# Combine weights by a DRAM row broadcast and GpSimd products, in place of a selector matmul, in a macaron transformer block

## The chip, the cores and the metric

One Trainium2 chip, one core. The metric is device time in microseconds of one execution. Three runs of the kernel before gave 747.24, 749.63 and 751.25 us.

## The reference, cut to what matters

A feed-forward stage, an attention stage and the same feed-forward stage again, on x of 1024 tokens by 256. Each feed-forward stage is a mixture of 8 experts of 176 hidden units, of which each token uses its best 2, and a shared expert of 176:

```python
def _expert(xt, w1, w2, w3, cw=None):
    h = silu(xt @ w1.T) * (xt @ w3.T)
    if cw is not None:
        h = cw[:, None] * h
    return h @ w2.T
scores = sqrt(softplus(xt @ gate_w.T))
_, idx = top_k(scores + gate_b, 2)
cw = einsum('tk,tke->te', take_along_axis(scores, idx, axis=1), one_hot(idx, E))
y = sum over e of _expert(xt, w1[e], w2[e], w3[e], cw[:, e])
z = _expert(xt, sw1, sw2, sw3)
x = x + 0.5 * (y + z)          # before and after x = x + attention(layernorm(x))
```

Attention has 16 heads of 128 and an ALiBi bias. `xt` is the normalised x.

## The kernel before, in words

The kernel is written engine by engine with semaphores; each engine runs its own list in the order written. Program order: `ffn(0)`, 16 heads (`run_heads`), `ffn(1)`. Everything below is about `ffn`.

The hidden units of all experts and the shared one are 1584 rows, cut into 13 tiles of 128 (JT). Tiles 0 to 10 belong to the 8 experts (JR = 1408 rows) and need a combine weight for each row and token; tiles 11 and 12 are shared. Tokens are worked in two halves of 512 columns. So there are 26 units (one tile, one half): units 0 and 1 shared, 2 to 23 weighted, 24 and 25 shared. For a unit d:

- TensorE `up`: eight matmuls of 512 columns into an A bank and a B bank (L1037);
- ScalarE: silu of the A bank into `ff_s` (L539); VectorE `gate`: B bank times `ff_s` into `ff_m` (L746);
- weighted units only: TensorE `spread` multiplies a one-hot matrix `expert_of` (which row belongs to which expert) with `cwT`, so that a PSUM bank holds the weight of each row and token (L1073); VectorE `weigh`: that bank times `ff_m` into `ff_h` (L827);
- ScalarE `hi`: rounding to fp32r, `hT_hi` (L530); VectorE `lo`: the rest, `hT_lo` (L834);
- TensorE `back`: eight matmuls of 256 columns with `down`, accumulated in banks 6 and 7 (L1085); after a half VectorE `add_half` adds them to x (L842).

The loop runs over steps. In step s TensorE does `up` of unit s, `spread` of unit s-4 and `back` of unit s-6; ScalarE silu of s and `hi` of s-5 (weighted); VectorE `gate` of s, `weigh` of s-4 and `lo` of s-5. After step 25 there are no `up` products and the rest drains. `ff_h` has two buffers, `hT_hi` and `hT_lo` three, `ff_m` and `ff_s` five. The A banks are 0, 1 and 6, the B banks 2, 3 and 7, but banks 6 and 7 are used only once, for unit 2; banks 4 and 5 (G_BANK) hold the spread weights.

Ahead of it the routing runs in small VectorE and ScalarE steps (counted by `s_rt_dve`) up to the weights of each token and expert, which are copied into zeroed rows `cw_rows`. In step 4 TensorE `combine_rows` transposes them in eight pieces (L1045), ScalarE copies them (L548) and VectorE adds the low part (`combine_lo`, L817), which gives `cwT`. GpSimd builds `expert_of` at the start (L381 to L394) and SP copies it to other partitions (L327). GpSimd has otherwise one job in `ffn(0)` after its start: the weight split of L415. SP issues all DMAs.

```python
def spread(g, half, jt):
    ...
    pe.matmul(ps[:, G_BANK + w % 2, :], expert_of[:, jt * P:(jt + 1) * P],
              cwT[:, half * HT:(half + 1) * HT], start=True, stop=True).then_inc(s_g, 1)
```

Of the kernel before, what the change touches and what calls it, by code (L numbers as in the profile page):

```python
# [33 lines left out]
def macaron_kernel(nc, x_in, w_qkv, w_proj, q_w, k_w, y_w, gate_w, gate_b, w_up_a, w_up_b, w_down, out):  # L34
# [26 lines left out]
    with ExitStack() as ctx:  # L61
        def sb(name, shape, dt=F32):
            return ctx.enter_context(nc.sbuf_tensor(name, shape, dt))
# [44 lines left out]
        expert_of = sb("expert_of", [P, JR], F32R)  # L108
# [3 lines left out]
        cwT = qT_hi[:, 0, :]  # L112
# [10 lines left out]
        cw_rows = sq[:, :, :].rearrange("p a (r e) -> p (a r) e", e=P)  # L123
        expert_f = flat[:, 0:T]
# [41 lines left out]
        A_BANKS, B_BANKS, G_BANK, ACC_BANK = (0, 1, 6), (2, 3, 7), 4, 6  # L166
# [14 lines left out]
        s_expert = sem("s_expert")  # L181
# [4 lines left out]
        s_cwzero = sem("s_cwzero")  # L186
        s_escratch, s_eof, s_dist, s_cast_d = sem("s_escratch"), sem("s_eof"), sem("s_dist"), sem("s_cast_d")
# [7 lines left out]
        s_rt_act, s_cwhi = sem("s_rt_act"), sem("s_cwhi")  # L195
# [9 lines left out]
        s_rt_dve, s_cwT = sem("s_rt_dve"), sem("s_cwT")  # L205
# [6 lines left out]
        s_a, s_b, s_g, s_down = sem("s_a"), sem("s_b"), sem("s_g"), sem("s_down")  # L212
# [3 lines left out]
        RT_DVE, RT_ACT = 22, 5  # L216
# [32 lines left out]
        def ab_slot(u):  # L249

            return u if u < 3 else (u + 1) % 2

        def ab_before(u):

            return u - 3 if u < 5 else u - 2
# [51 lines left out]
        def _(sp):  # L307
# [18 lines left out]
            sp.wait_ge(s_eof, 2)  # L326
            sp.dma_start(expert_of[32:32 + E, :].bitcast(F32), expert_of[0:E, :].bitcast(F32)).then_inc(s_expert, 16)  # L327
# [11 lines left out]
            for n in range(2):  # L339
                load_w(n, n)  # L340
                load_wp(n, n)
            for n in (2, 3):
                load_w(n, n % 2)
# [8 lines left out]
            load_down_tail()  # L352
            for half in range(2):
# [7 lines left out]
        def _(pool):  # L361
# [16 lines left out]
            def clear_combine_rows(f):  # L378

                need(pool, s_qkss, 2 * H * f)  # L380
                pool.memset(cw_rows[:, :, :], 0.0).then_inc(s_cwzero, 1)  # L381

            clear_combine_rows(0)


            for n, lo in enumerate(range(0, JR, T)):
                k = min(T, JR - lo)
                need(pool, s_eof, n)
                pool.memset(expert_f[:, 0:k], 1.0).then_inc(s_escratch, 1)
                pool.wait_ge(s_escratch, 2 * n + 1)  # L390
                pool.affine_select(out=expert_f[:, 0:k], in_=expert_f[:, 0:k], compare_op=ALU.is_ge, fill=0.0,
                                   base=lo, pattern=[[1, k]], channel_multiplier=-INTER).then_inc(s_escratch, 1)
                pool.wait_ge(s_escratch, 2 * n + 2)
                pool.affine_select(out=expert_of[:, lo:lo + k], in_=expert_f[:, 0:k], compare_op=ALU.is_ge, fill=0.0,  # L394
                                   base=INTER - 1 - lo, pattern=[[-1, k]], channel_multiplier=INTER).then_inc(s_eof, 1)
# [33 lines left out]

            split_w(0, 0)  # L430
            step_t = slope_step[:, :]
# [32 lines left out]
            clear_combine_rows(1)  # L464
            pool.wait_ge(s_scored, TB * H)
            pool.wait_ge(s_in_d, 64)
            pool.tensor_copy(down[:, :, :], stage_d[:, :, :]).then_inc(s_cast_d, 1)


        @block.scalar  # L470
        def _(act):
# [34 lines left out]
            def ffn(f):  # L506
# [25 lines left out]
                for step in range(2 * JT + LAG):  # L532
                    g = 2 * JT * f + step
                    if step < 2 * JT:
                        if g == 0:
                            act.wait_ge(s_eof, 2)
                        act.wait_ge(s_a, g + 1)
                        need(act, s_m, g - SRING + 1)
                        act.activation(ff_s[:, g % SRING, :], ps[:, A_BANKS[ab_slot(step)], :], ACT.Silu).then_inc(s_silu, 1)  # L539
                    d = step - LAG  # L540
                    if d >= 1 and weighted(d - 1):
                        hi(d - 1)
                    if d >= 0 and d < 2 * JT and not weighted(d):
                        hi(d)
                    if d == 0:
                        for half in range(2):
                            act.wait_ge(s_cwtr, 2 * f + half + 1)
                            act.activation(cwT[:, half_columns(half)], ps[:, G_BANK + half, :], ACT.Copy)\  # L548
                                .then_inc(s_cwhi, 1)
                    if f == 0 and step == JT:  # L550
                        split_w(0, 0, 0)
                    if f == 0 and step == 2 * JT - 1:

                        act.preload_act_table_set("natural_log_exp_and_others")
                        norm_factors(2)
                        row_shifts(2)
                    if f == 0 and step in (2 * JT, 2 * JT + 1):
                        k = 2 * (step - 2 * JT)
                        normalise(2, (k, k + 1))
                    if f == 0 and step == 2 * JT + 3:  # L560
                        stream_hi(2)
# [130 lines left out]
        def _(dve):  # L692
# [41 lines left out]
            def ffn(f):  # L734
# [68 lines left out]
                step(dve.scalar_tensor_tensor(r["cw"], r["rank"], 2.0, r["s"], ALU.is_lt, ALU.mult))  # L803
                dve.wait_ge(s_cwzero, f + 1)
                cw = R["cw"][:, :].rearrange("p (b e) -> p b e", b=TB)
                dve.tensor_copy(cw_rows[:, :, 0:E], cw)
                step(dve.tensor_copy(cw_rows[:, :, 32:32 + E], cw), wait=False)
# [3 lines left out]

                def combine_lo():

                    for half in range(2):
                        dve.wait_ge(s_cwhi, 2 * f + half + 1)
                        low = cwT[32:64, half_columns(half)]
                        dve.tensor_tensor(low, ps[32:64, G_BANK + half, :], low.bitcast(F32), ALU.subtract)\  # L817
                            .then_inc(s_cwT, 1)

                def weigh(d):  # L820

                    g = 2 * JT * f + d
                    w = weighted_before(f, d)
                    dve.wait_ge(s_m, g + 1)
                    dve.wait_ge(s_g, w + 1)
                    need(dve, s_hlo, g - 1)
                    dve.tensor_tensor(ff_h[:, w % 2, :], ps[:, G_BANK + w % 2, :], ff_m[:, g % SRING, :], ALU.mult)\  # L827
                        .then_inc(s_h, 1)
# [16 lines left out]
                for step_ in range(LAG, 2 * JT + LAG):  # L845
# [3 lines left out]
                    if weighted(d):  # L849
                        weigh(d)  # L850
# [4 lines left out]
                    if d == 0:  # L855
                        combine_lo()
# [9 lines left out]
            dve.wait_ge(s_const, 3)  # L866
# [140 lines left out]
        def _(pe):  # L1007
            pe.wait_ge(s_const, 3)
# [11 lines left out]
            def ffn(f):  # L1020
# [20 lines left out]
                def combine_rows():  # L1041

                    pe.wait_ge(s_rt_dve, RT_DVE * (f + 1))
                    for tb in range(TB):
                        last = pe.transpose(ps[:, G_BANK + tb // HB, (tb % HB) * P:(tb % HB + 1) * P],  # L1045
                                            cw_rows[:, tb, :], ident[:, :])
                        if tb % HB == HB - 1:
                            last.then_inc(s_cwtr, 1)
                    pe.wait_ge(s_expert, 16)

                def up(g, half, jt):
# [3 lines left out]
                    if u >= 3:  # L1055
                        pe.wait_ge(s_silu, 2 * JT * f + ab_before(u) + 1)
# [4 lines left out]
                    if u >= 3:  # L1061
                        pe.wait_ge(s_m, 2 * JT * f + ab_before(u) + 1)
                    product(B_BANKS[ab_slot(u)], up_b, jt, half).then_inc(s_b, 1)

                def spread(g, half, jt):

                    first = weighted_before(f, 0)
                    w = weighted_before(f, g - 2 * JT * f)
                    if w - first < 2:
                        pe.wait_ge(s_cwT, 2 * f + w - first + 1)  # L1070
                    else:
                        pe.wait_ge(s_h, w - 1)
                    pe.matmul(ps[:, G_BANK + w % 2, :], expert_of[:, jt * P:(jt + 1) * P],  # L1073
                              cwT[:, half * HT:(half + 1) * HT], start=True, stop=True).then_inc(s_g, 1)

                def back(g, half, jt):
                    if jt == TILES[0][0] and half == 0:
                        pe.wait_ge(s_cast_d, f + 1)
                    if jt == TILES[1][0] and half:
                        pe.wait_ge(s_acc, 4 * f + 2)  # L1080
# [11 lines left out]
                for step in range(2 * JT + LAG):  # L1092
# [5 lines left out]
                    if d >= 0 and weighted(d):  # L1098
                        spread(*units[d])
# [200 lines left out]
```

## Time and profile before

| what | value |
|---|---|
| median of 3 runs | 749.63 us (747.24 to 751.25) |
| span of the profiled execution | 750.6 us |
| its time beside the span | none is given apart from the three runs' |
| TensorE busy | 708.4 us, 94% |
| VectorE, ScalarE, GpSimd busy | 66%, 61%, 33% |
| mean granted TensorE clock | 0.978 |
| bytes moved by DMA | 14.24 MB, 19 GB/s |

Times are in microseconds from the start of the span unless marked ns. The first feed-forward stage's up products begin at 19.4 us and its last back products end at about 106.6; the second's lie between 663.6 and about 745.7. PE is TensorE, DVE VectorE, ACT ScalarE, POOL GpSimd, SPq SyncE's queue. Matmuls are pipelined, so one can start before the one ahead of it ends.

### The profile page before, as it was taken

How to read it: one execution, taken by the hardware profiler on the slowest of the kernel's cores; microseconds unless marked ns; L12 is line 12 of the kernel's file. 1: busy time of each engine (PE TensorE's matmuls, PEld its weight loads, DVE VectorE, ACT ScalarE, POOL GpSimd, SP SyncE). 2: the span in 40 equal slices, each digit the busy share in tenths (PEclk: the TensorE clock that was granted, in tenths of full speed). 3: DMA queues.
4: the chain of work that ended last, by engine and by line, in shares of the span. 5: the costliest groups of instructions: out<-in, count | busy, mean ns of one | idle time of the engine just before them, and what ended most of it. 6: DMA issues, size and time to landing. Idle time of an engine off the chain costs nothing.

```text
span 750.6 us, 14007 instructions
## 1 busy us (share of the span) xinstructions
PE 708.4 (94%) x4748; PEld 660.6 (88%) x4748; DVE 494.5 (66%) x1168; ACT 459.4 (61%) x1024; POOL 249.6 (33%) x156
## 2 busy tenths in 40 slices
PE   3899987999999999999999999999999999689997
PEld 2688876889999999999999999999999998668886
DVE  6856774466675756758485675847667585676665
ACT  5433364576686767767677676767768674544332
POOL 6300005345443533535344444534534330200000
PEclk9999997899999999999999999999999998999999
DMA  6100000000010000000000000000000000100000
GB/s 193 55 1 21 1 1 21 1 22 8 22 29 9 21 7 21 7 28 21 7 21 7 21 24 11 21 7 21 7 1 6 9 1 0 45 1 1 1 29 28
DMA packets 11392, 14.24 MB, mean 19 GB/s; under 512 B 1528, under 2 KB 8792, under 8 KB 11360
## 3 DMA queue, kind: packets, MB, share of 16 engines
q1 hardware_dynamic: 11360, 13.82, 6.0%
q8 instruction: 19, 0.31, 0.2%
q14 instruction: 13, 0.11, 0.1%
HBM read 12.72 MB, written 1.05 MB: 18 GB/s over the span
## 4 chain that ended last, share of the span: by engine, by line
PE 84%; DVE 8%; ACT 4%; issue 2%; POOL 1%; DMA 0%; DVEq 0%; ACTq 0%
PE ps L1140 18%; PE ps L1172 13%; PE ps L1121 13%; PE ps L1037 11%; PE ps L1150 8%; PE ps L1085 6%; PE ps L1214 5%; PE ps L1195 4%; PE ps L1186 4%; PE ps L1073 1%; DVE srow L723 1%; DVE bn L707 1%; DVE pT_lo L834 1%; DVE pT_lo L903 1%; DVE x L947 1%
## 5 line engine op out<-in xcount | busy, mean ns | idle before, releaser
L903 DVE TENSOR_TENSOR pT_lo<-ps,pT_hi 128x512 fp32r<-128x512 f32 (+1 forms) x192 | 101.7, 550 | 95.4 <-ACT pT_hi L598 95.4
L422 POOL TENSOR_TENSOR sq<-qkv 128x1024 f32<-128x1024 f32 x32 | 60.6, 1894 | 208.0 <-ACT qkv L592 208.0
L585 ACT ACTIVATE srow<-srow,neg_max 128x128 f32<-128x128 f32 (+7 forms) x128 | 98.9, 773 | 33.1 <-DVE neg_max L892 33.0
L592 ACT ACTIVATE qkv<-ps 128x384 f32<-128x384 f32 x128 | 62.5, 488 | 91.7 <-PE ps L1140 89.7
L1121 PE MATMUL ps<-kT,qT_hi 128*128 128x512 f32 (+3 forms) x384 | 111.2, 371 | 3.9 <-DVE qT_lo L908 2.8
L892 DVE CUSTOM_DVE_ANT_0 srow<-ps,alibi 128x128 f32<-128x128 f32 (+7 forms) x128 | 96.2, 752 | 6.7 <-issue 6.5
L598 ACT ACTIVATE pT_hi<-ps 128x512 fp32r<-128x512 f32 (+1 forms) x192 | 86.4, 485 | 11.1 <-PE ps L1150 10.2
L1140 PE MATMUL ps<-w_hi,xT_hi 128*128 128x384 f32 x256 | 90.7, 354 | 1.4 <-DVE xT_lo L731 1.4
L1172 PE MATMUL ps<-pT_hi,v_hi 128*128 128x256 f32 x320 | 90.0, 281 | 1.5 <-DVE pT_lo L903 1.5
L1172 PE MATMUL ps<-pT_lo,v_hi 128*128 128x256 f32 x320 | 90.0, 281 | 0.0
L1172 PE MATMUL ps<-pT_hi,v_lo 128*128 128x256 f32 x320 | 89.9, 281 | 0.0
L1140 PE MATMUL ps<-w_lo,xT_hi 128*128 128x384 f32 x256 | 87.8, 343 | 0.0
L1140 PE MATMUL ps<-w_hi,xT_lo 128*128 128x384 f32 x256 | 87.6, 342 | 0.0
L1150 PE MATMUL ps<-ident,srow 128*128 128x128 f32 x576 | 86.6, 278 | 0.5 <-DVE pT_lo L903 0.4
L428 POOL TENSOR_TENSOR qkv<-qkv,qk_r 128x1024 f32<-128x1024 f32 x32 | 60.8, 1899 | 77.5 <-ACT qk_r L612 77.5
L539 ACT ACTIVATE qkv<-ps 128x512 f32<-128x512 f32 x52 | 30.6, 597 | 80.3 <-PE ps L1037 80.3
L1121 PEld LDWEIGHTS ps<-kT,qT_hi 128*128 128x128 f32 x384 | 64.2, 194 | 11.2 <-DVE qT_lo L908 3.6
L1150 PEld LDWEIGHTS ps<-ident,srow 128*128 128x128 f32 x576 | 67.9, 144 | 3.0 <-issue 0.7
L1121 PE MATMUL ps<-kT,qT_lo 128*128 128x512 f32 (+1 forms) x192 | 67.4, 351 | 0.0
L746 DVE TENSOR_TENSOR srow<-ps,qkv 128x512 f32<-128x512 f32 x52 | 35.7, 691 | 41.5 <-PE ps L1037 40.5
L1172 PEld LDWEIGHTS ps<-pT_hi,v_hi 128*128 128x128 f32 x320 | 61.0, 191 | 1.8 <-DVE pT_lo L903 1.7
L1172 PEld LDWEIGHTS ps<-pT_lo,v_hi 128*128 128x128 f32 x320 | 61.0, 191 | 0.0
(150 smaller groups left out, 1733.9 us busy)
## 6 DMA issues: line engine op xcount, KB each, us to landing
raw<-w_qkv SPq DMA_DIRECT2D x16, 384.0 KB, 3.0
raw<-w_proj SPq DMA_DIRECT2D x16, 128.0 KB, 2.0
raw<-w_down SPq DMA_DIRECT2D x2, 768.0 KB, 6.5
x<-x_in SPq DMA_DIRECT2D x2, 512.0 KB, 4.0
out<-x SPq DMA_DIRECT2D x2, 512.0 KB, 2.9
srow<-w_up_a SPq DMA_DIRECT2D x1, 792.0 KB, 5.1
alibi<-w_up_b SPq DMA_DIRECT2D x1, 792.0 KB, 6.7
raw<-w_down SPq DMA_DIRECT2D x2, 24.0 KB, 6.6
```

Source lines behind the costliest of these rows:

```text
L422: pool.tensor_tensor(sq[:, :, :], qk, qk, ALU.mult).then_inc(s_sq, 1)
L428: pool.tensor_tensor(qk, qk, r, ALU.mult).then_inc(s_qkn, 1)
L585: act.activation(row, row, ACT.Exp, bias=neg_max[:, par, t:t + 1], scale=-1.0, accum_out=row_sum[:, par, t:t + 1]).then_inc(s_exp, 1)
L592: act.activation(qkv[:, tb, :], ps[:, M_BANK + tb % 2, 0:3 * D], ACT.Copy).then_inc(s_row, 1)
L598: act.activation(pair_part(pT_hi, t, b0, nb), chunk_bank(t, c, nb), ACT.Copy).then_inc(s_pthi, 1)
L892: dve.tensor_tensor_reduce(out=srow[:, P * ROW_AT[t]:P * ROW_AT[t] + k], in0=scores[:, 0:k], in1=alibi[:, par, T - k:T], scale=1.0, scalar ...
L903: dve.tensor_tensor(pair_part(pT_lo, t, b0, nb), chunk_bank(t, c, nb), pair_part(pT_hi, t, b0, nb).bitcast(F32), ALU.subtract).then_inc(s_ ...
L1037: last = pe.matmul(ps[:, bank, :], weights[:, c, jt * P:(jt + 1) * P], part[:, c, half * HT:(half + 1) * HT], start=n == 0, stop=n == 3)
L1121: last = pe.matmul(scores[:, k], a[:, par, q], b[:, par, k], start=n == 0, stop=n == 2)
L1140: last = pe.matmul(ps[:, M_BANK + tb % 2, 0:3 * D], a[:, c, tb * P:(tb + 1) * P], b[:, c, :], start=m == 0, stop=m == last_of)
L1150: last = pe.transpose(ps[:, PT_BANK + (FIRST[t] + c) % 2, b * P:(b + 1) * P], srow[:, (ROW_AT[t] + b0 + b) * P:(ROW_AT[t] + b0 + b + 1) * ...
L1172: last = pe.matmul(out_, a[:, par, s, :], b[:, PAIR_AT[u] + s, first:], start=s == 0 and m == 0, stop=s == blocks - 1 and m == 2, skip_gro ...
```

## The change

1. `cwT`, `expert_of`, `cw_rows`, the spread matmuls and `combine_lo` go. VectorE writes the weights of a token into `cw_col` (64 columns, expert by block); TensorE transposes it once; ScalarE copies 64x128 into `cw_row`.
2. SP writes `cw_row` to a DRAM tensor `cw_dram` of 8 experts by 1024 tokens, waits for it, and reads it back as 11 tiles `spread[jt]` of 128x512: each row of a tile is the weight row of its expert, so a tile takes one or two DMAs (`spans`), 18 in all. For the second half the same tiles are loaded again, each after its product of the first half. The tiles lie in `qT_hi`, `qT_lo` and `v_hi`.
3. `weigh` runs on GpSimd, `spread[jt]` times `ff_m`, both in SBUF. GpSimd's weight split stands between its two halves.
4. The banks 4 and 5 become third A and B banks used by every third unit; G_BANK becomes 6.

```diff
-        A_BANKS, B_BANKS, G_BANK, ACC_BANK = (0, 1, 6), (2, 3, 7), 4, 6
+        A_BANKS, B_BANKS, G_BANK, ACC_BANK = (0, 1, 4), (2, 3, 5), 6, 6
...
-            return u if u < 3 else (u + 1) % 2
+            return u % 3
+        def spans(jt):
+            cuts = [jt * P, *(j for j in range(INTER, JR, INTER) if jt * P < j < (jt + 1) * P), (jt + 1) * P]
+            return [(j // INTER, j - jt * P, k - jt * P) for j, k in zip(cuts, cuts[1:])]
...
+            def spread_weights(f):
+                sp.wait_ge(s_cwrow, f + 1)
+                sp.dma_start(cw_dram[f, :, :].rearrange("e (b t) -> (e b) t", t=P), cw_row[:, :]).then_inc(s_cwout, 16)
+                sp.wait_ge(s_cwout, 16 * (f + 1))
+                for half in range(2):
+                    for jt in range(JR // P):
+                        if half:
+                            sp.wait_ge(s_h, WEIGHTED * f + jt + 1)
+                        for e, first, end in spans(jt):
+                            row = cw_dram[f, e:e + 1, half_columns(half)]
+                            sp.dma_start(spread[jt][first:end, :], row.to_broadcast([end - first, HT]))\
+                                .then_inc(s_spread[jt], 16)
...
+            def weigh(f, half):
+                for jt in range(JR // P):
+                    w = WEIGHTED * f + half * (JR // P) + jt
+                    g = 2 * JT * f + SHARED + half * (JR // P) + jt
+                    pool.wait_ge(s_m, g + 1)
+                    pool.wait_ge(s_spread[jt], 16 * len(spans(jt)) * (2 * f + half + 1))
+                    need(pool, s_hlo, g - 1)
+                    pool.tensor_tensor(ff_h[:, w % 2, :], spread[jt], ff_m[:, g % SRING, :], ALU.mult).then_inc(s_h, 1)
+            weigh(0, 0)
             split_w(0, 0)
+            weigh(0, 1)
...
-                        for half in range(2):
-                            act.wait_ge(s_cwtr, 2 * f + half + 1)
-                            act.activation(cwT[:, half_columns(half)], ps[:, G_BANK + half, :], ACT.Copy)\
-                                .then_inc(s_cwhi, 1)
+                        act.wait_ge(s_cwtr, f + 1)
+                        act.activation(cw_row[:, :], ps[0:TB * E, G_BANK, 0:P], ACT.Copy).then_inc(s_cwrow, 1)
...
-                    if weighted(d):
-                        weigh(d)
...
-                    if d == 0:
-                        combine_lo()
...
-                    if d >= 0 and weighted(d):
-                        spread(*units[d])
```

TensorE, around step 4 and step 8 of `ffn(0)`. Before, with eight transposes and a selector matmul ahead of each weighted unit's back products (`expert_of` times `cwT`, which lies in qT_hi):

```order
L1045 MATMUL ps<-ident,sq 128x128 [waits s_rt_dve]
L1045 MATMUL ps<-ident,sq 128x128 x7
L1037 MATMUL ps<-xT_hi,up_a 128x512 [waits s_silu,s_expert]
...
L1037 MATMUL ps<-xT_lo,up_b 128x512
L1073 MATMUL ps<-qT_hi,expert_of 128x512 [waits s_h]
L1085 MATMUL ps<-kT,pT_hi 128x256 [waits s_hlo]
L1085 MATMUL ps<-kT,pT_lo 128x256
```

and now:

```order
L1030 MATMUL ps<-ident,cw_col 128x128 [waits s_rt_dve]
L1023 MATMUL ps<-xT_hi,up_a 128x512 [waits s_silu]
...
L1023 MATMUL ps<-xT_lo,up_b 128x512
L1056 MATMUL ps<-kT,pT_hi 128x256 [waits s_hlo,s_cwrow,s_cast_d]
L1056 MATMUL ps<-kT,pT_lo 128x256
```

Seven transposes and the matmul of each weighted unit are gone; the first back group waits for the copy of the weights.

VectorE, one steady step before (gate, weigh, lo):

```order
L746 TENSOR_TENSOR srow<-ps,qkv 128x512 [waits s_h,s_b,s_silu]
L827 TENSOR_TENSOR sq<-ps,srow 128x512 [waits s_hlo,s_g,s_m]
L834 TENSOR_TENSOR pT_lo<-sq,pT_hi 128x512 [waits s_hhi]
```

GpSimd now, the whole of `ffn(0)` after its start (qT_hi, qT_lo and v_hi are the spread tiles, srow is `ff_m`, sq is `ff_h`):

```order
L411 TENSOR_SCALAR alibi<-alibi 128x1024
L412 TENSOR_SCALAR alibi<-alibi 128x1024
L438 TENSOR_TENSOR sq<-qT_hi,srow 128x512 x4
L438 TENSOR_TENSOR sq<-qT_lo,srow 128x512 x4
L438 TENSOR_TENSOR sq<-v_hi,srow 128x512 x3
L416 TENSOR_TENSOR w_lo<-raw,w_hi 128x768
```

The product left VectorE's step, which is now gate and lo, and stands 11 times ahead of GpSimd's weight split and 11 times behind it.

## Rows read from the trace of the kernel before

**Rows 1.** The page: busy us of each engine, share of the span, instructions
```profile
PE 708.4 (94%) x4748; PEld 660.6 (88%) x4748; DVE 494.5 (66%) x1168; ACT 459.4 (61%) x1024; POOL 249.6 (33%) x156
```

**Rows 2.** Waits of TensorE, 19 to 105 us: us in total, times, longest
```profile
PE ps L1037 <- ACT qkv L539: 2.8, 1, 2.8
PE ps L1085 <- DVE pT_lo L834: 2.0, 4, 0.8
```

**Rows 3.** Waits of TensorE, 655 to 750 us
```profile
PE ps L1037 <- ACT qkv L539: 1.2, 1, 1.2
PE ps L1085 <- DVE pT_lo L834: 0.9, 2, 0.6
```

**Rows 4.** Chain of waits in order of time, first stage: start, us, what
```profile
54.20 1.84 PE ps L1037 x8
56.27 0.95 PE ps L1085 x8
57.22 1.85 PE ps L1037 x8
```

**Rows 5.** Groups by line, 0 to 115 us: busy us, mean ns, idle before
```profile
L539 ACT ACTIVATE qkv<-ps 128x512 f32<-128x512 f32 x26 | 15.3, 597 | 40.8 <-PE ps L1037 40.8
L827 DVE TENSOR_TENSOR sq<-ps,srow 128x512 f32<-128x512 f32 x22 | 15.0, 681 | 0.3
L530 ACT ACTIVATE pT_hi<-sq 128x512 fp32r<-128x512 f32 x22 | 13.7, 621 | 0.0
...
L1073 PE MATMUL ps<-qT_hi,expert_of 128*128 128x512 f32 x22 | 8.6, 389 | 0.0
```

**Rows 6.** Timeline, transposes of both stages: start, us, engine, line, operation, idle before
```profile
33.23 1.04 PE L1045 MATMUL ps<-ident,sq 128*128 128x128 f32 x8
34.02 0.48 PE L1037 MATMUL ps<-xT_hi,up_a 128*128 128x512 f32 x1
...
674.55 1.09 PE L1045 MATMUL ps<-ident,sq 128*128 128x128 f32 x8
```

**Rows 7.** Timeline, drains of both stages
```profile
98.11 0.39 PE L1085 MATMUL ps<-kT,pT_hi 128*128 128x256 f32 x1 [0.63 <-DVE pT_lo L834]
...
737.64 0.68 DVE L827 TENSOR_TENSOR sq<-ps,srow 128x512 f32<-128x512 f32 x1
...
738.98 0.39 PE L1085 MATMUL ps<-kT,pT_hi 128*128 128x256 f32 x1 [0.63 <-DVE pT_lo L834]
```

**Rows 8.** Groups of GpSimd, whole span
```profile
L422 POOL TENSOR_TENSOR sq<-qkv 128x1024 f32<-128x1024 f32 x32 | 60.6, 1894 | 208.0 <-ACT qkv L592 208.0
...
L445 POOL TENSOR_TENSOR wp_lo<-raw,wp_hi 128x256 fp32r<-128x256 f32 x16 | 11.8, 739 | 27.2 <-ACT wp_hi L671 27.2
```

**Rows 9.** Timeline, GpSimd's split beside VectorE's low part
```profile
60.12 1.86 POOL L415 TENSOR_TENSOR w_lo<-raw,w_hi 128x768 fp32r<-128x768 f32 x1 [33.70 <-ACT w_hi L566]
60.36 2.17 DVE L834 TENSOR_TENSOR pT_lo<-sq,pT_hi 128x512 fp32r<-128x512 f32 x1
...
62.58 0.38 PE L1085 MATMUL ps<-kT,pT_hi 128*128 128x256 f32 x1 [0.28 <-DVE pT_lo L834]
```

**Rows 10.** DMA issues (KB each, median us to landing), and one issue on SP
```profile
raw<-w_qkv SPq DMA_DIRECT2D x16, 384.0 KB, 3.0
raw<-w_proj SPq DMA_DIRECT2D x16, 128.0 KB, 2.0
raw<-w_down SPq DMA_DIRECT2D x2, 768.0 KB, 6.5
...
raw<-w_down SPq DMA_DIRECT2D x2, 24.0 KB, 6.6
...
17.98 0.43 SPq L335 DMA_DIRECT2D raw<-w_proj  x1
```

**Rows 11.** Timeline, ScalarE's high part of unit 0
```profile
33.00 0.62 ACT L530 ACTIVATE pT_hi<-srow 128x512 fp32r<-128x512 f32 x1
```

More of the change, by code:

```diff
@@ L180, in macaron_kernel @@
         s_wp = [sem(f"s_wp{i}") for i in range(2)]
-        s_expert = sem("s_expert")
+        s_cwout = sem("s_cwout")
+        s_spread = [sem(f"s_spread{i}") for i in range(JR // P)]
         s_out = sem("s_out")
@@ L341, in _ @@
                 load_wp(n, n)
+            spread_weights(0)
             for n in (2, 3):
@@ L352, in _ @@
             load_down_tail()
+            spread_weights(1)
             for half in range(2):
@@ L376, in _ @@
             pool.memset(stage_d[:, JT - 1, :], 0.0).then_inc(s_zeroed, 1)
[L378 to L395, printed above, removed]
+            pool.memset(cw_col[:, TB * E:P], 0.0).then_inc(s_const, 1)
             pool.wait_ge(s_in_b, 16)
@@ L467, in _ @@
             pool.tensor_copy(down[:, :, :], stage_d[:, :, :]).then_inc(s_cast_d, 1)
+            for half in range(2):
+                weigh(1, half)
         @block.scalar
@@ L802, in ffn @@
                 step(dve.tensor_reduce(r["rank"], gt[:, :, :], AX_X, ALU.add))
[L803 to L807, printed above, removed]
+                by_expert = cw_col[:, 0:TB * E].rearrange("p (e b) -> p b e", b=TB)
+                step(dve.scalar_tensor_tensor(by_expert, R["rank"][:, :].rearrange("p (b e) -> p b e", b=TB), 2.0,
+                                              R["s"][:, :].rearrange("p (b e) -> p b e", b=TB), ALU.is_lt, ALU.mult),
+                     wait=False)
                 assert steps[0] == RT_DVE * (f + 1)
@@ L810, in ffn @@
                 gate(3)
[L812 to L828, printed above, removed]
                 def lo(d):
@@ L864, in ffn @@
                 add_half(1)
-            dve.wait_ge(s_const, 3)
+            dve.wait_ge(s_const, 4)
             for m in range(2):
@@ L1007, in _ @@
         def _(pe):
-            pe.wait_ge(s_const, 3)
+            pe.wait_ge(s_const, 4)
             def transpose_stream(m):
@@ L1043, in combine_rows @@
                     pe.wait_ge(s_rt_dve, RT_DVE * (f + 1))
[L1044 to L1049, printed above, removed]
+                    pe.transpose(ps[:, G_BANK, 0:P], cw_col[:, :], ident[:, :]).then_inc(s_cwtr, 1)
                 def up(g, half, jt):
@@ L1061, in up @@
                     if u >= 3:
-                        pe.wait_ge(s_m, 2 * JT * f + ab_before(u) + 1)
+                        pe.wait_ge(s_m, 2 * JT * f + u - 2)
                     product(B_BANKS[ab_slot(u)], up_b, jt, half).then_inc(s_b, 1)
[L1065 to L1074, printed above, removed]
                 def back(g, half, jt):
@@ L1078, in back @@
                         pe.wait_ge(s_cast_d, f + 1)
+                        pe.wait_ge(s_cwrow, f + 1)
                     if jt == TILES[1][0] and half:
```

31 lines of the change are left out of this document (13 added, 18 removed).

## The prediction

> **What bounds the kernel now.** I read the page's shares first: the reader is to see TensorE at 94%, VectorE at 66%, ScalarE at 61% and GpSimd at 33% [rows 1]. Shares are averages over stages, and the change touches only the two feed-forward stages (19 to 107 us and 663 to 746 us), so I read next what TensorE waits for in each. In the first it waits 2.8 us once for ScalarE and 2.0 us in four pieces for VectorE's low parts [rows 2]; in the second 1.2 and 0.9 us [rows 3]. In some 85 us that is nothing: TensorE is the bound of the steady stretch of both.
>
> The chain of waits shows what one step of that stretch costs: eight up matmuls of 1.84 us, eight back matmuls of 0.95 us, and the next step's first up matmul 3.02 us after this one's (54.20 to 57.22) [rows 4]. The sum leaves 0.23 us (54.20 + 1.84 = 56.04, the back group starts at 56.27). In that hole stands the selector matmul of L1073; its group shows 22 of them and no idle time ahead of them [rows 5]. So one selector matmul costs the bound engine 0.23 us, not the 389 ns of its record: matmuls are pipelined.
>
> **Selector matmuls removed.** There are 22 in each stage, those of units 2 to 23, each four steps after its up products. 19 of them (steps 6 to 24) stand ahead of the last up group in a stretch in which TensorE never rests: 19 x 0.23 = 4.4 us a stage, 8.7 in all. The last three stand in the drain behind the last up group, where TensorE waits for the low parts: 0.63 us at 98.11 and 0.63 at 738.98 [rows 7]. They free nothing there, and I count none of them.
>
> **Transposes.** Eight become one. The eight begin at 33.23 and the next up matmul at 34.02; in the second stage they cost 1.09 us with the hand-over [rows 6]. Seven eighths of 0.8 us is 0.7; twice, 1.4 us. VectorE's two small copies of the weights go too; TensorE takes the transposes up in program order right behind an up group, so I price them at nothing.
>
> **Weighting moved to GpSimd.** VectorE loses 22 multiplications of 681 ns a stage [rows 5]; it was not the bound in the steady stretch, so I count nothing for them there. In the drain of the second stage VectorE runs the weighting at 737.64 between its gate and the low part, and TensorE waits for that low part until 738.98 [rows 7]. Without the weighting this low part comes 0.6 us earlier; what follows (GpSimd's slower product, then high part, then low part, with two buffers) gives part of it back, and I take 0.4 us. In the first stage's drain ScalarE's table load and norm factors set the pace: nothing. GpSimd did nothing like this here, so the price is bounded: an f32 product of 1024 columns takes 1894 ns, one of 256 columns (with a cast) 739 ns [rows 8]. 512 columns lie a third of the way: 1.12 us, ends 0.74 and 1.89. In a step of 2.79 us GpSimd has room, since it starts unit d as soon as the low part of unit d-2 is done, two steps ahead of ScalarE's need. Its only other job in the first stage, the weight split, moves behind 11 products; heads need it only 40 us later.
>
> GpSimd and VectorE do disturb each other, though. The low part at 60.36, which reads two SBUF tiles, takes 2.17 us instead of 0.68 beside GpSimd's split of 60.12 to 61.98, and TensorE then stands 0.28 us at 62.58 [rows 9]. The Trainium skill says why in "SBUF — State Buffer", section on who interferes with whom: a VectorE instruction with two SBUF inputs and a GpSimd instruction that reads SBUF exclude each other for a whole instruction; the trace agrees, since the low part ends 0.55 us after the split does. Here it can cost a low part up to 1.12 us. After an up group ends, VectorE needs 0.6 (gate) + 1.12 + 0.7 = 2.4 us and TensorE asks for that low part 2.79 us after: still covered. The 0.28 us stall should go, as VectorE has one job fewer in that step: -0.3 us. The Trainium skill, "GPSIMD Engine Reference", § 4.1 Engine selection, speaks against this move: elementwise work with two inputs is about twice as slow there. By it a product would take about 1.4 us (twice 681 ns), and the sum would stand, because the step has room.
>
> **Weights by DRAM.** The new path is: ScalarE's 64x128 copy, a transfer out, a transfer in (128 copies of one 2 KB row, 256 KB a tile), GpSimd's product, high part, low part, back matmuls. The first one has nothing ahead of it to hide behind but TensorE's program order. Clock it in the first stage. ScalarE ends the high part of unit 0 at 33.62 [rows 11], the copy at about 33.9. A 128 KB load lands 2.0 us after issue and one of 384 KB after 3.0 [rows 10]: out 2.0, in 2.5, 0.3 for hand-overs, so the tile is there at 38.7; product 39.8, high part (0.62) 40.4, low part (0.68) 41.1. TensorE meanwhile does four up groups and two back groups from about 33.4: 33.4 + 4 x 1.84 + 2 x 0.95 = 42.7. The margin is 1.6 us, so I take 0, and the same in the second stage. The nearest rows on the far side are the 24 KB and 768 KB loads of a crowded queue, 6.6 and 6.5 us [rows 10]: two such would stall 7 us a stage, which I keep as the far end.
>
> Issuing: SP's own rows are 0.43 us [rows 10], 18 broadcasts for 11 tiles, so 0.7 us a tile against 2.79 us of step. The second half's 18 wait one by one for GpSimd to free the tile and are needed 11 units later: hidden. Queued behind them on SP is only the loading of the third head's weights, later by some 6 us and needed 50 us after that.
>
> **Buffers.** Up banks go from two in steady use to three. TensorE waits for none of them after its one wait for the first silu, which ScalarE's table load sets [rows 2, 3] and which stays: nothing. The selector's build on GpSimd and its small transfer at the start end before up products begin: nothing.
>
> **Sum.** 8.7 + 1.4 + 0.4 + 0.3 = 10.8 us. The profiled execution has a span of 750.6 us, 1.0 above the median of 749.63, so the span goes to 739.8 and the median to **738.8 us** (-1.4%). What a measurement of this kernel tells from no change is about 0.5%, 3.7 us.
>
> **Rivals.**
> - Late first tile (742.5 us). If both transfers take 3 to 4 us, margin 1.6 us is overrun by some 1.8 us, twice: +3.7. For it: small loads and crowded ones took longer here. Against: the queue is empty at that time. 12%.
> - No gain (748.5 us). A product near the far end of 1.89 us that falls on a low part each time gives VectorE 0.6 + 1.7 + 0.7 = 3.0 us a step, and TensorE's step stays about 3.02. For it: the 2.17 us row. Against: the product starts when a low part has just ended and VectorE then waits for TensorE. That the selector matmuls were free anyway belongs here; the 0.23 us hole speaks against it. 8%.
> - Slower: the broadcast is too slow. TensorE's step eats a tile in 2.79 us, 44 tiles; the change turns to a loss where a tile takes over 2.79 + 10.8 / 44 = 3.04 us on the DMA engines. The slowest big load is 768 KB in 6.5 us [rows 10], which for 256 KB is 2.2 us; if reading one row 128 times halves that rate, 4.3 us: 44 x 1.5 = 66 us more, 805 us. For it: no row shows a repeated source. Against: twice as slow as anything seen. 12%. The Trainium skill, "DMA: Bandwidth & Descriptors", § Latency and other measured facts, has reads whose streams fall on the same channels at half rate, 103 GB/s, which is an estimate of 2.5 us a tile; by it the forecast would hold narrowly, and no run here shows it yet.
>
> **Numbers.** The forecast has 68%. Its own range is 736 (all 44 slots pay, 10.1 us, and some more at the hand-overs) to 741; late tiles reach 746. Faster is forecast plus late tiles less a little, 0.79; same 0.08; slower 0.13. The range 735.5 to 747 leaves out the slow broadcast and most of no gain.
>
> **What would show it.** Right: back groups followed by up groups at steps of 2.79 us; no L1073 group; GpSimd with 44 products near 1.1 us; TensorE's waits in both stages no longer than now; broadcasts landing in 2 to 3 us; heads' stretch unchanged. Wrong: TensorE waiting for low parts with GpSimd's product late behind a DMA (one long wait: first tile; a wait in every step: rate), low parts of over 1.5 us in every step, or a step still at 3.02 us.

## The result, and the profile after

The changed kernel takes 738.64 us (median of 4 runs, 737.48 to 741.37), the one before 749.06 us in the same comparison (4 runs, 747.24 to 751.25): ratio 0.9857, 95% interval 0.9823 to 0.9892. The forecast was 738.8 us. The profiled execution took 739.14 us with a span of 737.4 us, 13.2 less than the 750.6 before.

The page of the changed kernel: busy us, share of the span and instructions of each engine; the granted TensorE clock in 40 slices; the DMA traffic; and two of the DMA issues with the median us to landing.

```profile
PE 693.9 (94%) x4690; PEld 649.2 (88%) x4690; DVE 466.8 (63%) x1116; ACT 457.8 (62%) x1022; POOL 300.8 (41%) x193
PEclk9999987999999999999999999999999999989999
DMA packets 18321, 25.81 MB, mean 35 GB/s; under 512 B 2704, under 2 KB 10096, under 8 KB 18288
...
qT_hi<-cw_dram SPq DMA_DIRECT2D x8, 256.0 KB, 5.8
...
qT_lo<-cw_dram SPq DMA_DIRECT2D x4, 256.0 KB, 3.9
```

Against [rows 1], TensorE lost 58 matmuls (44 selectors, 14 transposes), VectorE 27.7 us, and GpSimd gained 51.2. DMA moved 11.6 MB more than before, which is 44 tiles of 256 KB.

The chain of waits of the changed kernel in the first stage (start, us, what), to be held against [rows 4]:

```profile
54.38 1.84 PE ps L1023 x8
56.23 0.95 PE ps L1056 x8
57.18 1.84 PE ps L1023 x8
```

The hole of 0.23 us is gone: 54.38 + 1.84 + 0.01 is 56.23, and a step takes 2.80 us instead of 3.02. What TensorE waits for in the first stage and its drain, 19 to 105 us (us in total, times, longest), shows the price, where [rows 2] has 2.0 us in four pieces for the low parts:

```profile
PE ps L1056 <- DVE pT_lo L824: 2.9, 3, 1.6
PE ps L1023 <- ACT qkv L550: 2.8, 1, 2.8
```

The spans can be cut at three marks of each stage that both kernels have: the start of its first up matmul, the start of the matmul behind its last up matmul (here the drain begins), and the start of the add to x at the end of its drain. Before and after are profiled twice each (the second pair are runs s10 and s9 below). All in us:

| stretch | before | after | before again | after again | forecast of the change |
|---|---|---|---|---|---|
| start | 19.37 | 18.89 | 19.30 | 19.56 | 0 |
| stage 1 | 76.55 | 70.82 | 75.27 | 70.42 | -5.4 |
| drain 1 | 10.94 | 12.83 | 10.95 | 13.02 | 0 |
| heads, to the next up matmul | 556.70 | 552.90 | 556.62 | 554.25 | 0 |
| stage 2 | 73.22 | 68.04 | 73.23 | 67.98 | -5.1 |
| drain 2 | 9.21 | 9.26 | 9.21 | 9.26 | -0.4 |
| tail | 4.65 | 4.68 | 4.65 | 4.67 | 0 |
| span | 750.6 | 737.4 | 749.2 | 739.2 | |

The two stages give -5.7 and -5.2 in the first pair, 10.9 us together, and -4.9 and -5.2 in the second, 10.1, where 10.4 were forecast. The pairs differ in stage 1, where a stretch at half clock lies at 20 us in one of the four profiles and at 28 in the others (see the last section). Two stretches moved that the forecast held still: drain 1 is 1.9 to 2.1 us longer, the heads 2.4 to 3.8 us shorter.

**The first tile.** The timeline of the changed kernel, the whole path of the first weights (start, us, engine, line, what, idle before and what ended it):

```profile
33.03 0.27 ACT L558 ACTIVATE cw_row<-ps 64x128 f32<-64x128 f32 x1
33.33 0.51 SPq L334 DMA_DIRECT2D cw_dram<-cw_row  x1
35.16 3.58 SPq L342 DMA_DIRECT2D qT_hi<-cw_dram  x6
38.30 2.71 POOL L438 TENSOR_TENSOR sq<-qT_hi,srow 128x512 f32<-128x512 f32 x2 [12.37 <-DMA qT_hi<-cw_dram]
39.62 0.64 ACT L543 ACTIVATE pT_hi<-sq 128x512 fp32r<-128x512 f32 x1 [0.44 <-POOL sq L438]
40.33 1.23 DVE L824 TENSOR_TENSOR pT_lo<-sq,pT_hi 128x512 fp32r<-128x512 f32 x1
```

The way out takes 1.8 us (33.33 to 35.16), the way in 3.1 with its hand-over (to 38.30), the product 1.3. The low part takes 1.23 us instead of 0.68, since it runs beside GpSimd's second product (39.72 to 41.01), and ends at 41.56. TensorE starts that back group at 42.10, so the margin is 0.5 us. In the second stage the same path starts at 666.89, and the way in takes 4.0 us (668.68 to the product at 672.65); the low part ends at 675.74 and the back group starts at 675.80, some 0.15 us later than the steps alone would bring it.

**The rate.** Windows of the changed kernel while the first half's tiles load (stretch, us; busy us and count of PE, PEld, DVE, ACT, POOL; granted clock; share of the DMA engines; GB/s):

```profile
41.00:43.00 2.00, 2.00 (x14) 1.79 (x13) 1.21 (x3) 1.12 (x2) 1.28 (x2) 1.00 0.88 273
...
51.00:55.00 4.00, 4.00 (x25) 3.54 (x25) 2.31 (x4) 1.12 (x2) 1.31 (x2) 1.00 1.00 227
```

The DMA engines are full here, at 227 to 273 GB/s: 256 KB (0.262 MB) takes 1.0 to 1.2 us, against the 2.8 us of a step. The median landing of 5.8 us above is a queue that runs ahead of its users, no lateness. The 103 GB/s that the Trainium skill ("DMA: Bandwidth & Descriptors", § Latency and other measured facts) gives for copies whose rows lie 4 or 8 MiB apart, with reads falling on the same channels as an inferred reason, do not show here: repeated reads of one row ran at over twice that.

**Drain 1.** The timeline of the changed kernel, 91 to 99 us:

```profile
91.30 0.39 PE L1056 MATMUL ps<-kT,pT_hi 128*128 128x256 f32 x1 [0.49 <-DVE pT_lo L824]
...
94.14 0.39 PE L1056 MATMUL ps<-kT,pT_hi 128*128 128x256 f32 x1 [1.62 <-DVE pT_lo L824]
...
94.25 1.29 POOL L438 TENSOR_TENSOR sq<-v_hi,srow 128x512 f32<-128x512 f32 x1 [1.54 <-DVE pT_lo L824]
...
94.90 1.20 DVE L824 TENSOR_TENSOR pT_lo<-sq,pT_hi 128x512 fp32r<-128x512 f32 x1 [0.81 <-ACT pT_hi L543]
...
96.15 0.58 PE L1056 MATMUL ps<-kT,pT_hi 128*128 128x256 f32 x1 [0.79 <-DVE pT_lo L824]
...
96.74 0.41 PE L1056 MATMUL ps<-kT,pT_hi 128*128 128x256 f32 x1
...
98.02 1.61 PE L1002 MATMUL ps<-ident,ysq 128*128 128x128 f32 x8
```

Three waits of 0.49, 1.62 and 0.79 us stand between the back groups; before they were 0.63 [rows 7], 0.79 and 0.28, with a selector matmul run inside each of the first two gaps. Counted from where the drain begins (95.92 us before, 89.70 now), the back group behind the second wait starts at 4.44 us in both kernels: ScalarE's table load and norm factors set it. The next one starts at 5.94 us before and 6.45 now, since the low part of 94.90 takes 1.20 us instead of 0.69 beside the product of 94.25 to 95.54. From 96.15 a back matmul takes 0.41 us instead of 0.28, and the eight transposes 1.61 us instead of 1.04: TensorE is at its lower level (1.2 of 2.4 GHz; the granted clock is 0.50 from 96 to 98 us). In drain 2 nothing was gained, since the last two products now queue behind each other:

```profile
725.20 2.81 POOL L438 TENSOR_TENSOR sq<-v_hi,srow 128x512 f32<-128x512 f32 x2 [1.50 <-DVE pT_lo L824]
...
727.47 1.08 DVE L824 TENSOR_TENSOR pT_lo<-sq,pT_hi 128x512 fp32r<-128x512 f32 x1 [1.85 <-ACT pT_hi L543]
...
728.61 0.39 PE L1056 MATMUL ps<-kT,pT_hi 128*128 128x256 f32 x1 [1.36 <-DVE pT_lo L824]
```

The first product waits for a free one of two `ff_h` buffers, the second runs behind the first, and the low part behind the first runs beside the second.

### The profile page after: what moved, and what is told of

Its sections match the earlier page's. It is cut to its first block, busy times and chain, and to the rows that moved or that the text cites. A ratio compares the mean times of both kernels' runs of the same rounds, so it can differ in the third digit from the quotient of the medians.

```text
span 737.4 us, 13942 instructions
## 1 busy us (share of the span) xinstructions
PE 693.9 (94%) x4690; PEld 649.2 (88%) x4690; DVE 466.8 (63%) x1116; ACT 457.8 (62%) x1022; POOL 300.8 (41%) x193
## 4 chain that ended last, share of the span: by engine, by line
PE 84%; DVE 7%; ACT 5%; issue 2%; POOL 1%; DMA 0%; DVEq 0%; ACTq 0%; POOLq 0%
PE ps L1109 18%; PE ps L1141 14%; PE ps L1090 13%; PE ps L1023 12%; PE ps L1119 8%; PE ps L1056 6%; PE ps L1183 5%; PE ps L1164 4%; PE ps L1155 3%; DVE srow L732 1%; DVE bn L716 1%; PE ps L1002 1%; DVE pT_lo L889 1%; DVE x L933 1%; ACT srow L594 1%
```

## The experiments

Ratios are to the kernel before on the same chip. Stretches are of each run's profiled execution, cut as in the table above.

### s1: the selector matmul twice, in the kernel before

```diff
-                    pe.matmul(ps[:, G_BANK + w % 2, :], expert_of[:, jt * P:(jt + 1) * P],
-                              cwT[:, half * HT:(half + 1) * HT], start=True, stop=True).then_inc(s_g, 1)
+                    for _ in range(2):
+                        last = pe.matmul(ps[:, G_BANK + w % 2, :], expert_of[:, jt * P:(jt + 1) * P],
+                                         cwT[:, half * HT:(half + 1) * HT], start=True, stop=True)
+                    last.then_inc(s_g, 1)
```

> The kernel before, with every selector matmul issued twice into the same bank. Theory (TensorE is the bound and a selector matmul costs 0.23 us of it, 19 of 22 in each stage counted): 38 x 0.23 = 8.7 us slower, 1.2%; the step grows from 3.02 to 3.25 us. Rival (the selector matmul is hidden and the gain came from elsewhere): no change.

757.94 us against 751.61 (ratio 1.0071, 1.0048 to 1.0093). Its chain of waits:

```profile
52.39 1.84 PE ps L1037 x8
54.23 0.45 PE ps L1074 x2
54.69 0.95 PE ps L1087 x8
55.64 1.84 PE ps L1037 x8
```

A step is 3.25 us, one more 0.23 than before. Stage 1 is 80.14 us (+3.6 on 76.55), stage 2 77.28 (+4.1 on 73.22). So each such matmul costs the bound engine 0.23 us, as removed or as added. The whole kernel became 6.3 us slower, less than the 8.7 expected. That VectorE's read of the selector's bank set the old step has no support: in [rows 2] all of TensorE's waits for VectorE in the stage but one of 0.28 us lie in the drain, and s2 below has VectorE do the product without that bank, at the new step.

### s2: the product on VectorE again, weights still by DRAM

```diff
-                    pool.tensor_tensor(ff_h[:, w % 2, :], spread[jt], ff_m[:, g % SRING, :], ALU.mult).then_inc(s_h, 1)
...
+                    dve.tensor_tensor(ff_h[:, w % 2, :], spread[jt], ff_m[:, g % SRING, :], ALU.mult).then_inc(s_h, 1)
```

> The changed kernel, with the 22 products of each stage on VectorE (reading the loaded tiles from SBUF) instead of GpSimd. Theory: the place of the product is worth nothing in the steady stretch, step stays 2.79 us; in the drains the port collisions and GpSimd's longer product go, so 1 to 2.5 us faster than the changed kernel in all (about 737). Rival (GpSimd's relief of VectorE is what pays): slower than the changed kernel, 741 to 745, with a step above 2.79 us.

743.15 us against 751.61 (0.9894, 0.9872 to 0.9917), which is 3.5 us above the changed design of s3 on the same chip. The step is still 2.79 us, stages 1 and 2 take 71.51 and 68.37 us (0.7 and 0.3 more than after), drain 1 is back at 10.95 and the heads are at 556.24. My expectation missed: it named 737. What the stages lose stands in the timeline of s2 beside GpSimd's weight split, which [rows 9] show for the kernel before:

```profile
56.26 2.03 POOL L416 TENSOR_TENSOR w_lo<-raw,w_hi 128x768 fp32r<-128x768 f32 x1 [29.84 <-ACT w_hi L562]
56.51 2.33 DVE L820 TENSOR_TENSOR pT_lo<-sq,pT_hi 128x512 fp32r<-128x512 f32 x1
...
58.90 0.39 PE L1054 MATMUL ps<-kT,pT_hi 128*128 128x256 f32 x1 [0.90 <-DVE pT_lo L820]
```

The collision of low part and split now costs TensorE 0.90 us, where it was 0.28, and in each stage it waits 0.4 us for VectorE's add to x. The changed kernel has none of these waits. In s2 the half clock of stage 1 lies at 19 us; the four profiles of the changed order that have it there too (s5, s6, s7 and s12, at 19.5 to 20.5 us) have stages 1 of 69.5 to 70.1 us, 1.4 to 2.0 less than s2. So the steady step can be served by either engine, but the product on GpSimd is worth some 2 us in the two stages, and it costs 1.9 in drain 1. Heads aside, the two nearly cancel; the heads are taken up in s9 to s12.

### s3: two up banks instead of three

```diff
-            return u % 3
+            return u if u < 3 else (u + 1) % 2
...
-                        pe.wait_ge(s_silu, 2 * JT * f + u - 2)
+                        pe.wait_ge(s_silu, 2 * JT * f + ab_before(u) + 1)
```

> The changed kernel with the old rotation of up banks (two in steady use, banks 4 and 5 for unit 2 only). Theory: the third pair of banks is worth nothing, 738.6 +-1 and no wait of TensorE for silu or gate in the steady stretch. Rival: TensorE at 2.79 us a step now needs them, 0.1 us or more per step, 743 or more.

739.64 us (0.9848, 0.9824 to 0.9871); stages 70.82 and 68.05 us, the same as after to 0.01. The third bank of each kind is worth nothing.

### s4: a second transfer to DRAM ahead of the broadcasts

```diff
-                sp.dma_start(cw_dram[f, :, :].rearrange("e (b t) -> (e b) t", t=P), cw_row[:, :]).then_inc(s_cwout, 16)
-                sp.wait_ge(s_cwout, 16 * (f + 1))
+                for k in range(2):
+                    sp.dma_start(cw_dram[f, :, :].rearrange("e (b t) -> (e b) t", t=P), cw_row[:, :]).then_inc(s_cwout, 16)
+                    sp.wait_ge(s_cwout, 16 * (2 * f + k + 1))
```

> The changed kernel with one more write of the weights to DRAM and wait before the broadcasts (1.8 us later first tile in each stage). Theory: the margin of the first tile is 0.7 us in the first stage and nothing in the second (TensorE gets there 0.2 us late already), so 1.1 + 1.8 = about 3 us slower than the changed kernel, 741 to 742, with one wait of TensorE ahead of unit 2's back products in each stage. Rival (margin of 1.6 us and more as predicted): 0.5 us slower at most.

743.74 us (0.9899, 0.988 to 0.9918), 4.1 above s3, where about 3 were expected. Its chain of waits in the first stage:

```profile
38.89 3.91 DMA qT_hi<-cw_dram
...
44.03 0.96 DVE pT_lo L825
44.98 0.04 issue
45.03 2.08 PE ps L1057 x8
47.11 2.33 PE ps L1024 x8
49.44 0.95 PE ps L1057 x8
```

The DMA now leads the chain: TensorE waits 2.6 us, and the two groups behind the wait take 2.08 and 2.33 us instead of 0.95 and 1.84, at part of the clock. Stage 1 pays 4.1 us for a wait of 2.6, stage 2 1.7. The delay in stage 1 was more than the 1.8 us of one transfer: from the issue of the first write to the first product it is 8.4 us instead of 5.0, since the second write took 2.7 us and the way in 3.9. A late first tile is thus a real rival of this change, and it starts at a delay of 0.5 us in stage 1 and at once in stage 2. Drain 1 of this run tells something else. The waits of TensorE there are those of the changed kernel to the last digit:

```profile
95.67 0.39 PE L1057 MATMUL ps<-kT,pT_hi 128*128 128x256 f32 x1 [0.49 <-DVE pT_lo L825]
...
98.51 0.39 PE L1057 MATMUL ps<-kT,pT_hi 128*128 128x256 f32 x1 [1.62 <-DVE pT_lo L825]
...
100.51 0.39 PE L1057 MATMUL ps<-kT,pT_hi 128*128 128x256 f32 x1 [0.79 <-DVE pT_lo L825]
```

But the first back matmul behind the third wait takes 0.39 us, not 0.58: the clock stays at 1.00, and drain 1 takes 11.45 us, against 12.83. The windows of s4 around these waits:

```profile
97.00:101.00 4.00, 1.71 (x12) 1.50 (x13) 2.11 (x3) 4.00 (x10) 1.36 (x2) 1.00 0.00 0
100.00:104.00 4.00, 3.49 (x30) 3.49 (x31) 3.26 (x6) 2.86 (x6) 0.00 (x0) 1.00 0.00 0
```

### s5 and s12: matmuls without use in the gaps of drain 1

Eleven matmuls into an unused bank, put into the three gaps:

```diff
+        FILL = {2 * JT: 2, 2 * JT + 1: 6, 2 * JT + 2: 3}
...
+                    if f == 0 and step in FILL:
+                        pe.wait_ge(s_m, 24)
+                        for _ in range(FILL[step]):
+                            pe.matmul(ps[:, B_BANKS[2], :], up_b[:, 0, 0:P], xT_hi[:, 0, 0:HT], start=True, stop=True)
```

> The changed kernel with 11 idle matmuls (2, 6 and 3, into a free bank) ahead of the back products of units 20, 21 and 22 in the first stage's drain. Theory: the drain is 1.9 us longer than before (12.8 against 10.9 us) mostly because TensorE, without the selector matmuls between its waits, is granted half the clock from 96 to 98 us; kept busy it keeps the clock, and the drain takes 11.4 us. Rival (the collision of GpSimd's product with the low part is the whole of it): the drain stays at 12.8 or grows, granted clock or not.

> The filler kernel of s5 profiled a second time, since the kernel of s7 and s11 gave drain 1 once 10.95 us at the full clock and once 12.53 us at part of it. Theory A (the fillers keep the clock up): granted clock 1.00 from 88 to 104 us again, drain 1 near 10.5 us, heads 554 to 557. Theory B (s5 was a lucky execution like s7): a granted clock of 0.6 to 0.85 in two of the four-us slices from 94 to 102, drain 1 over 12 us, heads 551 to 554.5.

Windows of the changed kernel, then of s12, in drain 1 (columns as above):

```profile
92.00:96.00 4.00, 1.74 (x13) 1.33 (x11) 1.79 (x2) 4.00 (x11) 2.00 (x2) 0.97 0.00 0
96.00:100.00 4.00, 3.85 (x21) 3.85 (x22) 2.33 (x5) 2.40 (x5) 0.00 (x0) 0.60 0.00 0
```

```profile
92.00:96.00 4.00, 3.67 (x20) 2.60 (x19) 1.90 (x2) 4.00 (x11) 1.64 (x2) 1.00 0.00 0
96.00:100.00 4.00, 4.00 (x36) 4.00 (x36) 3.19 (x5) 2.14 (x5) 0.00 (x0) 1.00 0.00 0
```

TensorE is busy 1.74 of the 4 us ahead of the clock's fall to 0.60, with fillers 3.67, and the clock stays at 1.00. Drain 1 takes 11.45 us in s5 and in s12, where the changed kernel takes 12.83 and 13.02. That is also what s4 took at the full clock without fillers. So of the 1.9 us that drain 1 lost, 1.4 are the clock (12.83 - 11.45), and 0.5 (11.45 - 10.94) are the low part that is drawn out beside the product. Fillers twice without a fall agree with the theory that idleness ahead of it lets the clock fall, but since s4 kept the clock without them, and with TensorE busy only 1.71 of 4 us, they do not prove it. The whole kernel did not win by it: s5 takes 741.22 us (0.987, 0.9836 to 0.9904), s12 735.64 in its one run, with heads of 554.86 and 551.12; of s12's theory the clock in the drain came true, but not the drain of 10.5 us nor the heads of 554 to 557, and 551.12 lies in the range of its rival.

### s6, s7 and s8: shortening the chain in the drains

s6 does the high part of one unit (21) ahead of its place in ScalarE's list:

```diff
-                    if d >= 1 and weighted(d - 1):
+                    if d >= 1 and weighted(d - 1) and not (f == 0 and step == 2 * JT):
+                        hi(d)
```

s7 gives the product four buffers instead of two, so that GpSimd need not wait for a low part; s8 does both.

```diff
+        FRING = 4
...
-                    need(pool, s_hlo, g - 1)
-                    pool.tensor_tensor(ff_h[:, w % 2, :], spread[jt], ff_m[:, g % SRING, :], ALU.mult).then_inc(s_h, 1)
+                    need(pool, s_hlo, g - FRING + 1)
+                    pool.tensor_tensor(ff_at(w), spread[jt], ff_m[:, g % SRING, :], ALU.mult).then_inc(s_h, 1)
```

> The changed kernel with ScalarE's high part of unit 21 moved ahead of the table load and norm factors of the first drain. Theory: TensorE's wait of 1.6 us for unit 21 goes, the chain then hangs on GpSimd's product of unit 22; drain 1 about 11.5 us instead of 12.8. Rival (ScalarE's chain sets the end whatever the order): 12.8.

> The changed kernel with four product buffers instead of two, so GpSimd may run two units further ahead. Theory: the drains hang on GpSimd's products of units 22 and 23, which start only when the low part two units back is done; with four buffers both are done before the drain. Drain 2 falls from 9.3 to about 7.5 us, drain 1 from 12.8 to 12; steady step unchanged at 2.79. Rival (the drain hangs on VectorE and ScalarE alone): no change of either drain.

> High part early and four product buffers together. Theory: drain 1 about 10.5 us (TensorE bound nearly throughout, 6 back groups and the stream transposes), drain 2 about 7.5: 3 to 4 us faster than the changed kernel, 735. Rival: only one of the two pays, 737.

| run | us | ratio (95%) | drain 1 | heads | drain 2 |
|---|---|---|---|---|---|
| s6 | 740.25 | 0.9861 (0.9825 to 0.9897) | 12.59 | 552.93 | 9.25 |
| s7 | 737.06 | 0.9824 (0.9788 to 0.9860) | 10.95 | 556.50 | 7.65 |
| s8 | 738.42 | 0.9830 (0.9788 to 0.9872) | 12.66 | 554.26 | 7.65 |

s6 missed: it gathered the waits into one of 2.3 us and the clock fell all the same. Four buffers do what was expected in drain 2, 1.6 us less, in s7 and s8 and again in s11: in s7 the last product starts 1.1 us ahead of the drain and ends 0.2 us into it. In drain 1 they also take the last product away from the low part: s7 has 10.95 us there at the full clock, as the kernel before, against the 11.45 of s4. s7 is the fastest version with several runs, but its interval overlaps that of the change. s8 fell short of the 735 us and of the drain 1 of 10.5 that it was expected to give.

### s9, s10 and s11: the same kernels once more

s7 and s8 share their buffers, but not drain 1 or the heads. The changed kernel, the kernel before and that of s7 were therefore profiled again, unedited.

> The changed kernel as it is, profiled a second time. Open is whether the heads' 552.9 us (556.7 before) belong to the kernel or to one profiled execution. Theory A (the clock granted in drain 1 and in the heads follows from what TensorE did before it, so it repeats with the kernel): drain 1 again 12.6 to 13.0 us, heads 552.5 to 554.5, span 736.5 to 738.5. Theory B (the heads' length is chance from one execution to the next): heads anywhere in 552 to 557, with drain 1 still 12.6 to 13.0.

> The kernel before, profiled a second time. Theory A: drain 1 10.9 us, heads 556.5 to 557, span 750 to 751. Theory B: heads anywhere in 552 to 557, span 746 to 751.

> The changed kernel with four buffers for the gated product instead of two (as in s7), profiled a second time. Theory A: drain 1 near 10.9 us at the full clock and heads near 556.5, drain 2 7.65, span near 736.3. Theory B: drain 1 near 10.9 and drain 2 7.65, but heads anywhere in 552 to 557.

They took 740.87, 751.27 and 735.68 us, one run each; the first two stand in the table of stretches. The third has drain 1 at 12.53 us and heads of 551.05, against 10.95 and 556.50 in s7, by the same program; both theories of s11 had drain 1 near 10.9. Windows of s7, then of s11 (the third-last number is the granted clock):

```profile
96.00:100.00 4.00, 4.00 (x34) 4.00 (x33) 2.87 (x5) 1.42 (x3) 0.00 (x0) 1.00 0.02 4
104.00:140.00 36.00, 28.78 (x136) 26.05 (x137) 15.72 (x33) 17.38 (x41) 15.44 (x8) 0.76 0.04 12
```

```profile
96.00:100.00 4.00, 4.00 (x21) 4.00 (x22) 2.62 (x4) 2.85 (x6) 0.00 (x0) 0.57 0.00 0
104.00:140.00 36.00, 28.27 (x147) 25.51 (x146) 17.81 (x42) 18.24 (x45) 15.33 (x8) 0.86 0.04 12
```

s7 keeps the full clock in drain 1 and is granted 0.76 on average from 104 to 140; s11 has the low clock in drain 1 and 0.86 behind it. So the stretches at low clock differ between executions of one program. The same two values divide the kernel before from the changed kernel:

```profile
104.00:140.00 36.00, 28.36 (x138) 25.62 (x136) 17.09 (x39) 15.95 (x38) 11.65 (x6) 0.76 0.04 12
```

```profile
104.00:140.00 36.00, 28.16 (x147) 25.54 (x146) 17.82 (x42) 18.23 (x45) 15.34 (x8) 0.86 0.04 12
```

(s10 has 0.76 too, and s9 0.86.) In all profiles the heads' length goes with the time that they spend at half clock. That is 27.3 us in before, s10 and s7, with heads of 556.5 to 556.7; 20.5 us in after and s9, with 552.9 and 554.3; 13.7 us in s11 and s12, with 551.1. With half of that time taken off, the heads come to 542.6 to 544.3 us in all fourteen profiles, which differ by 5.9 us as they stand. The filler kernel shows the same: drain 1 equal to 0.01 us, heads 3.7 us apart. In drain 1 the changed order with two buffers met the low clock in four of five profiles (after, s9, s3, s6, and not s4), with four buffers in two of three (s8, s11, and not s7), with fillers in none of two, with the product on VectorE not in its one, and the old order (before, s10, s1) in none of three. That makes it likely that the change invites the low clock there, and shows that it does not compel it.

The kernel before has such executions too, among its runs beside the experiments: spans of 745.1, 745.6 and 745.9 us at a mean granted clock of 0.983 to 0.986, the others 749.1 to 751.1 at 0.978 to 0.982. The heads' gain is therefore clock, and not to be credited to the change as work saved. Whether the change makes the shorter heads more frequent stays open: all five profiles of its order with two buffers and no fillers lie at 551.9 to 554.3, all three of the old order at 556.6 to 556.9, but the four-buffer kernel alone spans 551.1 to 556.5.

## Why the prediction came out, step by step

- **Selector matmuls, 8.7 us: right.** The step fell from 3.02 to 2.80 us, and s1 raised it to 3.25 by one more matmul. The last three of a stage saved nothing in drain 1, as said: the back group with the longest wait starts 4.44 us into it in both kernels.
- **Transposes 1.4 and the split's stall 0.3: right, a little low.** From the transposes to the next up matmul TensorE took 0.79 us before (33.23 to 34.02) and 0.85 in stage 2; now it takes 0.02 in both, so they gave 1.6. TensorE has no wait between 43 and 89 us any more, the weight split's of 0.28 us included, and s2 has it at 0.90. Together with the selector matmuls this is the 10.1 to 10.9 us of the stages, where 10.4 were forecast.
- **Drain 2, 0.4 us: wrong, it was 0.** The first low part does come 0.6 us earlier, as worked out (its back group starts 1.60 us into the drain instead of 2.21), but the last product waits for one of two buffers and then for the product ahead of it, and the back group behind it starts at 5.13 us instead of 5.09; s7 frees them and drain 2 falls from 9.26 to 7.65 us. I had named the two buffers, and priced them too low.
- **Drain 1, "nothing": the step that failed, 1.9 us.** ScalarE's table load and norm factors do set the pace up to unit 21, as said, but behind them a low part is drawn out to 1.20 us by GpSimd's last product. That is 0.5 us, by the collision that I had read from [rows 9], and had weighed for the steady step only, where it is covered. The other 1.4 us are the clock after it (s4, s5 and s12 show the drain without it). I had counted the last selector matmuls as free work in a gap. In time they were; that TensorE is idler without them, and that the clock falls for it, is a likely cause of the 1.4 us, argued and not shown.
- **Product 1.12 us: it is 1.29,** 15% more and inside the bounds; 44 of them, so 7.5 us more of a GpSimd that is busy 41% of the span. It changed nothing in the steady stretch. It is nearer to the 1.4 us worked out from the Trainium skill ("GPSIMD Engine Reference", § 4.1 Engine selection).
- **The two engines' exclusion: right in kind.** Six low parts of the 44 are drawn out beside a product; they take 0.92 to 1.24 us instead of 0.68, and each ends 0.55 us after the product, as the low part of [rows 9] ends 0.55 us after the split. This agrees with the rule in the Trainium skill ("SBUF — State Buffer", section on who interferes with whom). The mean over the 22 of stage 1 is 0.79, so few meet one.
- **First tile, margin 1.6 us: it is 0.5 in stage 1 and gone in stage 2.** In stage 1 the transfers were as clocked: the tile was used from 38.3 us on and TensorE's back group started at 42.1, where I had 38.7 and 42.7. The margin went behind the tile: product, high part and low part took 3.3 us instead of 2.4, of which 0.55 is the low part that meets the second product, again the collision that I had weighed for the steady step only. In stage 2 the way in took 0.8 us more. The "late first tile" was the closest rival: 0.15 us came true of it, and s4 shows that one more transfer makes it whole.
- **The slow broadcast (805 us) and no gain (748.5): neither.** A tile takes 1.0 to 1.2 us of the queue against a break-even of 3.04, and the hole in the step was real.
- **Banks, issuing on SP: nothing, right** (s3 for the banks; every tile after the first was there before its product).
- **Heads "unchanged": right in the work, missed in the profile,** by -2.4 to -3.8 us of granted clock. TensorE's waits "no longer than now" missed too: for low parts it waits 2.9 us in all in stage 1 with its drain, where it was 2.0.

The total agrees to 0.2 us with the measured median, and that closeness is luck: the span gained 13.2 us in the profiled pair, of which 10.9 are the forecast mechanism, 1.9 were lost in drain 1, 3.8 came from the clock in the heads and 0.5 from the start.

## What to carry to other kernels

A matmul that spreads a small table costs the bound engine 0.23 us (512 columns) in every step, and idle DMA engines can do the spreading, provided that the first tile has something to hide behind: count that one path instruction by instruction, with what it delays on other engines (here a low part, from 0.68 to 1.23 us). Read the drain as carefully as the steady stretch: a collision that the steady step covers shows there, as does a slower engine in a serial chain with two buffers, and what is taken out of a gap may change the clock behind it. And before a gain of a few us in a stretch with unchanged work is explained, profile the same kernel twice.

## What the runs showed of the hardware that I had not expected

- The granted clock falls to its lower level in different places in executions of one program. In the kernel before it was at 0.50 in one profile from 28 to 30 us and in the other from 20 to 22 us, and stage 1 took 76.55 and 75.27 us.
- A wait can cost TensorE more than its length: 2.6 us of waiting in s4 made stage 1 4.1 us longer, with a granted clock of 0.58 from 44 to 48 us, where the changed kernel has 1.00.
- Reading one 2 KB row of DRAM into 128 partitions ran at 227 to 273 GB/s with the queue full, and one product of two distinct 128x512 f32 tiles on GpSimd took 1.27 to 1.31 us in all but one of 44 cases. The one of 1.58 started at 725.20 us while a low part was running (724.94 to 725.63), so the exclusion delays GpSimd too.
